# Confirming landed gathers in pairs of groups, four and five groups behind the issue

**Trace summary.** The page is one execution under the profiler, slowest core; times in us unless marked ns, Lnnn a source line. Parts: engine busy times, 40 slices in busy tenths (PEclk is TensorE's granted clock), DMA queues, the critical chain, the costliest instruction groups (busy, mean ns, idle before and its releaser), DMA issues.

```text
span 744.3 us, 13143 instructions
## 1 busy us (share of the span) xinstructions
PE 573.0 (77%) x2918; PEld 404.2 (54%) x2918; DVE 496.9 (67%) x1427; ACT 350.8 (47%) x1157; POOL 415.7 (56%) x468
## 2 busy tenths in 40 slices
PE   4999999999248777777778877777787777786660
PEld 4788888888124454545445544555454555454440
DVE  4642311111156887797869998878887888898895
ACT  2444444444403545545546555446454456455442
POOL 0100000000377777777777777777777777777793
PEclk9999999999756999999989999999999999999886
DMA  9555494443566777666776777676666776774113
GB/s 282 155 207 188 169 306 199 177 177 161 139 174 164 187 187 191 178 172 188 194 185 163 185 191 193 183 195 175 170 188 186 189 199 175 169 196 118 35 40 133
DMA packets 76888, 131.43 MB, mean 177 GB/s; under 512 B 44179, under 2 KB 52920, under 8 KB 73587
## 3 DMA queue, kind: packets, MB, share of 16 engines
q1 hardware_dynamic: 53348, 71.35, 30.0%
q0 software_dynamic: 19168, 55.52, 29.4%
q10 hardware_dynamic: 4294, 3.73, 1.6%
HBM read 97.44 MB, written 33.11 MB: 175 GB/s over the span
## 4 chain that ended last, share of the span: by engine, by line
POOL 28%; PE 28%; issue 23%; DVE 9%; DMA 7%; ACT 1%; POOLq 1%; DVEq 1%; SPq 0%; ACTq 0%
POOL G L480 28%; PE psH L572 19%; DMA G<-table,idx 6%; PE psH L707 4%; DVE M L1224 2%; PE psE L562 2%; POOLq L476 1%; DMA Wnat<-in_W 1%; PE psH L542 1%; DVE st L1268 1%; DVE accW L1243 1%; DVE ohT L1141 1%; PE psX L551 1%; DMA sdst_d<-sdo 1%; PE psE L675 1%
## 5 line engine op out<-in xcount | busy, mean ns | idle before, releaser
L480 POOL DMA_INDIRECT G<-table,idx x392 | 376.5, 961 | 283.4 <-DMA sdst_d<-sdo 164.0
L707 PE MATMUL psH<-M,onehot 128*128 128x264 f32 x880 | 256.1, 420 | 70.1 <-DVE M L1224 68.9
L707 PEld LDWEIGHTS psH<-M,onehot 128*128 128x128 f32 x880 | 165.3, 202 | 120.9 <-issue 55.6
L798 ACT ACTIVATE apart<-iota_f,negslot 128x128 f32<-128x128 f32 x440 | 151.9, 393 | 9.2 <-DMA sdst_d<-sdo 5.6
L1224 DVE TENSOR_TENSOR M<-G,psH 128x528 f32<-128x528 f32 x220 | 151.5, 696 | 0.5 <-PE psH L698 0.4
L572 PE MATMUL psH<-WTh,xT 128*128 128x512 f32 x400 | 137.3, 405 | 0.0
L1243 DVE TENSOR_TENSOR accW<-psH,accW 128x264 f32 x220 | 94.6, 430 | 33.3 <-PE psH L707 24.0
L772 ACT COPY hbuf<-psH 128x512 f32<-128x512 f32 x100 | 58.8, 588 | 88.7 <-PE psH L572 88.7
L806 ACT ACTIVATE onehot<-apart 128x256 f32<-128x256 f32 x220 | 88.2, 401 | 5.8 <-PE psH L707 5.8
L572 PEld LDWEIGHTS psH<-WTh,xT 128*128 128x128 f32 x400 | 75.3, 188 | 16.2 <-issue 0.2
L838 ACT COPY ssx<-G 128x16 f32 x220 | 30.1, 204 | 107.9 <-POOLq L471 90.2
(11 more groups left out here) (173 smaller groups left out, 476.1 us busy)
## 6 DMA issues: line engine op xcount, KB each, us to landing
table<-hbuf SPq DMA_DIRECT2D x24, 1088.0 KB, 4.1
drow<-dst_d SPq DMA_DIRECT2D x22, 640.0 KB, 6.6
sdw<-sdst_d SPq DMA_DIRECT2D x220, 48.0 KB
typ<-typ_d SPq DMA_DIRECT2D x44, 160.0 KB
G<-table,idx POOLq DMA_INDIRECT x392
msk<-mask_d SPq DMA_DIRECT2D x22, 160.0 KB
xres<-in_x ACTq DMA_DIRECT2D x6, 512.0 KB, 9.3
Wnat<-in_W SPq DMA_DIRECT2D x8, 256.0 KB, 10.2
```

Of the source, the lines that this page charges most:

```text
L480: nc.gpsimd.indirect_dma_start(G[:, g % RING, t, :], None, table, bass.IndirectOffsetOnAxis(ap=idx[:, g, t:t + 1], axis=0)).then_inc(gath[ ...
L707: mm = nc.tensor.matmul(psP[s % 2][:, 0:ROW], onehot[:, s % HOTS, t, :], M[:, s % MSGS, t, :], start=t == 0, stop=t == T - 1)
L798: a_ = nc.scalar.activation(apart[:, s % 2, t, :], iota_f[:, :], ACT.Abs, bias=negslot[:, s, t:t + 1])
```

**Old kernel.**

- median of 3 runs: 746.31 us (745.51 to 746.57)
- the profiled execution: 746.03 us, span 744.3 us
- GpSimd busy: 415.7 us (56%)
- VectorE busy: 496.9 us (67%)
- TensorE busy: 573.0 us (77%)
- gathers, L480: 392 of 961 ns mean
- chain of waits, largest: GpSimd's gathers 28%, "issue" 23%

**Reference program.**

```python
h_all = jnp.einsum('nf,rof->rno', x, W).reshape(r, n, h, d)
h_src = h_all[edge_type, src]
h_dst = h_all[edge_type, dst]
scores = jnp.einsum('ehd,hd->eh', h_src, attn_src) + jnp.einsum('ehd,hd->eh', h_dst, attn_dst)
scores = jnp.where(scores > 0, scores, NEG_SLOPE * scores)
amax = jnp.maximum(jax.ops.segment_max(scores, dst, num_segments=n), 0.0)
w = jnp.exp(scores - amax[dst])
denom = jax.ops.segment_sum(w, dst, num_segments=n) + 1e-12
w = w / denom[dst]
msg = h_src * w[..., None]
out = jax.ops.segment_sum(msg, dst, num_segments=n)
...
x = _layernorm(x + out)
```

**Patch.** A confirmation now waits for two groups one after the other and raises `landed` by two. It stands behind every odd group g only, and covers groups g - 5 and g - 4. The last four groups are confirmed in two pairs behind the loop.

```diff
-BEHIND = 3
+BEHIND = 5
...
             def arrived(g):
-                pool.wait_ge(gath[g % FLIGHT], 16 * T * (g // FLIGHT + 1))
-                pool.nop(nofuse=True).then_inc(landed, 1)
+                for e in (g, g + 1):
+                    pool.wait_ge(gath[e % FLIGHT], 16 * T * (e // FLIGHT + 1))
+                pool.nop(nofuse=True).then_inc(landed, 2)
...
-                if g >= BEHIND:
+                if g >= BEHIND and g % 2 == 1:
                     arrived(g - BEHIND)
-            for g in range(GROUPS - BEHIND, GROUPS):
+            for g in range(GROUPS - BEHIND + 1, GROUPS, 2):
                 arrived(g)
```

**Predicted.** The prediction took GpSimd's pace of issuing gathers to bound the kernel from 196 to 692 us. Its terms, 0 + 2.51 - 1.64 = 0.9 us, added to 746.3 us gave 747.2 us, in the range 745.4 to 749.8 us.

**Outcome.** The kernel needs nearly the same time, 0.39% more.

With the confirmations in pairs the kernel took 748.19 us, median of 14 runs (746.67 to 750.89), against 744.98 us for the kernel before in the same series (14 runs). The ratio is 1.0039, 95% interval 1.0026 to 1.0053: slower by 2.9 us, with 1.9 to 3.9 us in the interval. (The 746.31 us of the first table is the median of the first three of these 14 runs.

A forecast was written before the change was run, and what follows sets the result against it.

The forecast's parts named there:

- the late group: Group 186, needed by the last batch but one: even, so confirmed only with its successor, 2.51 us later.
- halving the no-ops saves nothing: On GpSimd: confirmations cost it nothing, gaps with wait and no-op being as long as those without; saves about 0 us.
- GpSimd's pace stays: From 196 to 692 us GpSimd's issue of gathers sets the pace, with steady 0.3 us gaps; about 2.51 us per group.
- a confirmation comes with the landing: GpSimd's sequencer runs ahead of its engine, so ScalarE learns of a group about 3 us after a gather's start.
- The rival of a short queue: GpSimd's queue holds only four gathers ahead; pair 186 and 187 confirmed 4.5 us late, 2.9 us at the end: 749.2 us.
- The slack of 1.64 us: VectorE's wait for the last batch's logits at 697.08 us, claimed to swallow 1.64 us of the 2.51 us delay.
- the likeliest outcome, within 0.2%: Whole kernel's time within 0.2% of before: chance 0.55, against 0.07 for faster and 0.38 for slower.

**Why the prediction had the late group right and a third of the cost.**

**The cause.** The kernel is slower because one confirmation near the end comes late. The last batch but one needs group 186. In a pair, that group is confirmed only when group 187 has landed, 2.51 us later (two gathers of 1.25 us). VectorE works in order and needs some 22 us from that batch's first scan to the last batch's, so the delay goes to the last scan, behind which 47 us of unchanged code lead to the end. With six pairs in the tail alone the kernel took 746.78 us against 743.95 us (1.0038, the change itself 1.0039). With pairs in the same tail shifted by one group, so that 186 was the second of its pair, it took 744.75 us against 744.22 us (0.9998, 95% interval 0.9987 to 1.0009; the ratio is taken over all runs and not from the medians).

**That halving the no-ops saves nothing and GpSimd's pace stays: right.** The gaps between gathers are 0.3 us before and after, and the two traces of kernels with pairs nearly throughout and no late group 186 have 494.3 and 494.5 us from first to last gather, against 495.0 and 494.2 us in the two traces of before. The 496.8 us in the changed kernel's own trace did not come back in them; there 37 of the 392 gathers took 1.00 us or more, and 26 to 34 in the other seven traces.

**That a confirmation comes with the landing: right.** Before, ScalarE copied the scores that it had waited for 3.10 us after the start of group 186's second gather; with the change it did so 3.20 us after that of group 187's. The Trainium skill, "Perfetto Trace Analysis", section "DMA Instruction — SWDGE (GPSIMD)", says that the recorded end of such an instruction is the end of writing descriptors and not of moving data; the trace agrees, with 0.95 us recorded and about 3 us to the confirmation.

**The rival of a short queue: wrong, though its 2.9 us is what was measured.** It had GpSimd's sequencer reach the wait for a pair only when a later gather starts, 4.5 us late. With single confirmations five groups behind, they came 3.12 us after the gather in the middle, as in the kernel before.

**The slack of 1.64 us: wrong.** This is the step that missed. The forecast took the wait of VectorE before the last scan from one trace and let it swallow 1.64 of the 2.51 us, which left 0.9 us. In a second trace of the same kernel the wait was 0.37 us, and the four other traces without a late group 186 had 0.39, 0.39, 0.41 and 0.57 us. Of the 1.27 us between the two, 0.48 us is TensorE's logits for the last batch: 1.14 us at a mean granted clock of 0.72 around them in the first trace, 0.66 us at 1.00 in the second. Most of the rest is that the batch before had it the other way round, 0.66 us in the first trace and 1.14 us in the second, and that group 186's confirmation took 0.33 us less in the first (3.10 and 3.43 us from the gather to ScalarE's copy), so that VectorE reached its wait earlier. The Trainium skill, "TensorE: Matmul & The Clock Gate", section "Part 1: The HAM clock gate", gives two clocks, 1.2 and 2.4 GHz; the trace agrees in kind, with the same four matmuls 1.7 times as long. The sum with the ordinary slack is 2.51 - 0.37 = 2.1 us. The traces show the same: the last scan starts 7.0 and 7.1 us after the last gather's start with a late group 186, and 5.1 us in four of the six without (5.3 and 5.6 us in the others), 1.9 to 2.0 us more.

**The time, 747.2 us forecast and 748.19 us measured.** It lies in the range, but the likeliest outcome, within 0.2%, did not come: the kernel is slower by 0.39%, or 2.9 us (1.9 to 3.9 us). That the two times are only 1.0 us apart is in part luck, as the forecast started from 746.3 us, the median of three runs, and the median of 14 is 744.98 us; from there the same sum gives 745.9 us.

**What stays open.** The 1.9 to 2.0 us at the last scan are at the lower end of the measured interval, and the traces show still less of them at the end. From the last gather's start to the end of the span it is 54.2 us with the change and 53.9 us with the pairs in the tail alone, and 52.6 to 53.2 us in the six traces without a late group 186, 1.2 us less in the mean: behind the last scan the two take 47.2 and 46.8 us, the six 47.2 to 48.1 us. The granted clock from 700 to 743 us was 0.77 in the two and in the first trace of the kernel before, and 0.68 to 0.72 in the five others. Between this 1.2 us and the 2.9 us of the timed runs (2.8 us with the pairs in the tail alone) some 1.7 us, by the middle of the interval, have no place in any trace. Single traces cannot settle it, as both of the kernel before are of executions slower than its median (746.03 us against 744.98 us, 745.41 us against 743.98 us).

Nor do the parts add up. With pairs up to group 183 and a tail of single ones the kernel was 0.16% slower (0.05 to 0.27%), with pairs throughout but 186 second in its pair 0.27% (0.14 to 0.40%, where nothing had been expected), and with single ones five behind 0.13% (0.04 to 0.22%), while the unchanged kernel against itself was 0.06% faster (0.04% slower to 0.16% faster). The tail alone has 0.38% and the whole change no more than 0.39%. In the traces of the two kernels with pairs before the tail and no late group 186 the extra time is mostly there before the first gather, behind a drop of the granted clock from 20 to 30 us; no trace ties any of it to the confirmations. The mean granted clock of a run was lowest in the three kernels with pairs before the tail, 0.923, 0.926 and 0.927 in the median of their runs, against 0.930 to 0.935 in the others. From 250 to 690 us their traces have 0.95, and the five others 0.96 or 0.97. The gathers, which set the pace there, were no slower for it in the two kernels without a late group 186. Whether pairs in the steady part cost something of their own stays open.

**What to carry to other kernels.**

Ask of every batched signal which unit the consumer needs last, and where it falls in its batch: signals that save no time for a producer that never waits can still cost the consumer one unit's period. In the steady part such a delay was absorbed here (494.3 and 494.5 us of gathers with pairs, 494.2 and 495.0 us without); price it at the last two rounds, where it has no later round to hide in. And don't subtract a slack that one trace shows before knowing what made it, on both sides: here the awaited matmuls ran at a lowered clock and those of the round before at the full one, and a second trace had 0.37 us in place of 1.64 us.

**What the runs showed of the hardware that was not expected.**

The start of the second stage moves between executions of code that is the same: the first gather came at 196.4 to 197.2 us in six traces, and at 198.2 and 198.5 us in the two where the granted clock was 0.83 from 20 to 30 us; in the six it was 1.00 there. TensorE is busy without a break from 30 to 180 us in all eight, so no wait in that stretch can give the time back. A difference of 1.5 us between two single profiles of this kernel can be that alone.

GpSimd's gathers are 0.95 us long, but 26 to 37 of the 392 in a trace take 1.0 to 1.4 us. In the first trace of before, 14 of 26 such gathers overlap VectorE's subtraction in L1214, against 2% of the ordinary ones, and 13 of 26 overlap SyncE's issue of the mask load (L341), against 4%. The two come together, and no run here tells which of them lengthens the gather, or whether either does: in the seven other traces only 8 to 16 of 28 to 37 overlap them, and the others overlap neither. The Trainium skill, "SBUF — State Buffer", section "Who interferes with whom", says that an operation of this kind on VectorE takes only the read side of the port pair shared with GpSimd, and infers that the writing of descriptors is not held up by it. No run here isolates the subtraction.
